# The opening of an attention phase, reordered: inputs, weights, banks and the first value products

**Trace summary.** How to read it: one execution, slowest core, us unless ns; L and a number is a source line. 1 busy time by engine, 2 the same in 40 slices (tenths; PEclk the granted TensorE clock), 3 DMA queues, 4 the chain that set the end, 5 groups by cost and what they waited for, 6 DMA issues and landing times. The chain is left out here.

```text
span 4888.5 us, 106176 instructions
## 1 busy us (share of the span) xinstructions
PE 4668.6 (96%) x41612; PEld 3256.8 (67%) x41612; DVE 3661.0 (75%) x6947; ACT 2855.8 (58%) x5313; POOL 1981.7 (41%) x2479
## 2 busy tenths in 40 slices
PE   6999999999999999999999989999999998999999
PEld 3667666667777777766666656666666666656666
DVE  4988888896666666679998867877787757846555
ACT  3889988989999899888888911111111113122111
POOL 1111111116777777741010057777777771200000
PEclk9999999999999999999999989999999999999999
DMA  2122221111121121211111142222222230132553
GB/s 88 51 65 60 58 65 58 54 43 57 52 57 52 47 55 55 55 48 49 56 51 44 34 109 56 60 48 60 60 52 60 52 51 31 36 117 99 200 201 150
DMA packets 220177, 329.26 MB, mean 67 GB/s; under 512 B 84257, under 2 KB 149025, under 8 KB 216481
## 3 DMA queue, kind: packets, MB, share of 16 engines
q1 hardware_dynamic: 170528, 295.83, 18.6%
q0 software_dynamic: 49152, 26.63, 4.0%
HBM read 201.80 MB, written 103.74 MB: 63 GB/s over the span
## 5 line engine op out<-in xcount | busy, mean ns | idle before, releaser
L473 DVE CUSTOM_DVE_ANT_0 sc<-ps,mb 128x1024 f32<-128x1024 f32 x1024 | 1246.0, 1221 | 485.4 <-PE ps L729 283.1
L386 ACT ACTIVATE pT<-ps 128x512 f32<-128x512 f32 x2048 | 1113.0, 598 | 232.2 <-PE ps L738 228.3
L926 ACT ACTIVATE x_hid<-x_ps,x_b 128x512 f32<-128x512 f32 x512 | 351.0, 687 | 1479.0 <-PE x_ps L917 1478.9
L378 ACT ACTIVATE sc<-sc,top 128x1024 f32<-128x1024 f32 x1024 | 1183.1, 1155 | 47.2 <-DVE top L473 43.4
L738 PEld LDWEIGHTS ps<-ident,sc 128*128 128x128 f32 x8192 | 897.0, 141 | 454.7 <-issue 435.4
L738 PE MATMUL ps<-ident,sc 128*128 128x128 f32 x8192 | 1108.7, 279 | 0.2 <-ACT pT L386 0.2
L1079 POOL DMA_INDIRECT m_G<-tab_scratch,m_arena x768 | 898.9, 1170 | 263.1 <-issue 226.7
L917 PE MATMUL x_ps<-x_xT,x_w 128*128 128x512 f32 x2048 | 926.8, 599 | 19.5 <-PEq L1441 10.5
L935 PE MATMUL x_ps<-x_w,x_hid 128*128 128x256 f32 x4096 | 937.2, 381 | 0.0
L935 PEld LDWEIGHTS x_ps<-x_w,x_hid 128*128 128x128 f32 x4096 | 765.7, 190 | 151.5 <-issue 59.9
L290 POOL TENSOR_SCALAR var<-mv 128x1 f32<-128x1 f32 x256 | 70.0, 274 | 1579.7 <-DVE mv L441 1579.0
(11 more groups left out here) (231 smaller groups left out, 4536.4 us busy)
## 6 DMA issues: line engine op xcount, KB each, us to landing
adjb<-in_adj SPq DMA_DIRECT2D x128, 512.0 KB
early_scratch<-x_y SPq DMA_DIRECT2D x92, 512.0 KB
l_early<-early_scratch SPq DMA_DIRECT2D x23, 2048.0 KB, 8.5
xb<-in_x SPq DMA_DIRECT2D x128, 128.0 KB, 4.0
qd<-qf SPq DMA_DIRECT2D x128, 128.0 KB
x_scratch<-xb SPq DMA_DIRECT2D x128, 128.0 KB
xnT_scratch<-xn2T SPq DMA_DIRECT2D x32, 512.0 KB, 4.7
x_xT<-xnT_scratch SPq DMA_DIRECT2D x32, 512.0 KB, 5.3
```

What stands on the lines that cost most here:

```text
L378: act.activation(sc[:, u % SCR, :], sc[:, u % SCR, :], ACT.Exp, bias=top[:, u % 16:u % 16 + 1], scale=-1.0, accum_out=den[:, u % 16:u % 16 ...
L386: act.activation(pT[:, u % PTR, half * 512:half * 512 + 512], ps[:, T0 + half, :], ACT.Copy).then_inc(s_pc, 1)
L473: dve.tensor_tensor_reduce(out=sc[:, u % SCR, :], in0=ps[:, at:at + 2, :].rearrange("p b n -> p (b n)"), in1=mb[:, T % 4, :], scale=1.0, s ...
L926: act.activation(self.hid[:, n % 2, f, :], self.ps[:, f % 2, :], ACT.Gelu, bias=self.b1[:, n % NE, f:f + 1]).then_inc(self.s_act, 1)
```

**Timings so far.**

- time, median of 3: 4886.45 us (4885.72 to 4892.64)
- time of the profiled execution: 4890.24 us
- its span in the profile: 4888.5 us
- TensorE busy over the span: 4668.6 us (96%)
- VectorE, ScalarE, GpSimd busy: 3661.0, 2855.8, 1981.7 us
- TensorE busy from 20 to 40, 40 to 60, 60 to 80 us: 10.97, 12.82, 12.69 us

**Computes.**

```python
x = x + gnn(layernorm(x), adj, Wq, bq, Wk, bk, Wv, bv, Wo, bo)    # 16 x 1024 x 256
# gnn: Q, K, V = projections of the normed x, 8 heads of 32
scores = einsum('bhnd,bhmd->bhnm', Q, K) * SCALE
scores = where(adj[:, None] == 0, -inf, scores)
out = einsum('bhnm,bhmd->bhnd', softmax(scores), V) @ Wo.T + bo
x = x + ffn(layernorm(x), W_gat, att_src, att_dst, ..., edge_index)
```

**Patch.** x and the adjacency are issued first on SyncE; the query and key weights and their biases go out on ScalarE's queue (semaphore `s_w`), the other weights on SyncE's behind x (`s_w2`). VectorE measures eight tiles in a row into arrays of their own, and GpSimd inverts the deviations in groups of four, four and three. The first eight transposes go through banks 0 to 3, the first six projections alternate between banks 4 and 5, and the first eight value products use several banks (bank 7 and 6 in the loop as before). Value products 2 to 7 stand behind the first scores. The edge segments and adjacency tiles 2 and 3 are issued behind the duplicates of q. The diff, cut:

```diff
-            for dst, src in ((wq, d.wqT), (wk, d.wkT), (wv, d.wvT), (wo, d.woT)):
-                sp.dma_start(dst[:, :, :], weights(src)).then_inc(s_w, 16)
...
+        GROUPS0 = ((0, 4), (4, 8), (8, LN_LEAD))
+        def bank_of_values(j):
+            return B6 if j % 2 == 0 or j >= V_LEAD else 3 if j == 1 else T0 + 1
+        def bank_of_norms(j):
+            return j % 4 if j < TN else B7
+        def bank_of_projection(n):
+            return T0 + n % 2 if n < KQ_LEAD else B7
...
         # block.sync
-            for j in range(4):
+            for j in range(TN):
                 load_x(j)
             load_adj(0)
             load_adj(1)
-            for j in range(4, X_LEAD):
+            for dst, src in ((wv, d.wvT), (wo, d.woT), (wgat, d.wgat)):
+                sp.dma_start(dst[:, :, :], weights(src)).then_inc(s_w2, 16)
...
+            for j in range(TN, X_LEAD):
                 load_x(j)
-            load_segment(0)
-            load_segment(1)
             sp.wait_ge(s_setup, 8)
             for n in range(NBSEG):
                 sp.dma_start(d.cells.rearrange("(b c) a -> b (c a)", b=P)[:, n * BSEG:(n + 1) * BSEG], kept[:, 0:BSEG]).then_inc(s_empty, 16)
+            for n in range(KQ_LEAD):
+                duplicate(n)
             load_adj(2)
             load_adj(3)
-            for n in range(KQ_LEAD):
-                duplicate(n)
+            load_segment(0)
+            load_segment(1)
...
         # block.gpsimd
+            pool.sem_inc(s_ready, 1)
...
             pool.memset(tab[:, :, :, :], 0.0).then_inc(s_ready, 1)
-            pool.wait_ge(s_w, 16 * 21)
-            for j in range(LN_LEAD + 1):
-                invert_deviation(0, j)
-                if j:
-                    add_bo(j - 1)
+            for a, b in GROUPS0:
+                pool.wait_ge(s_var[0], b)
+                pool.tensor_scalar(var0[:, a:b], mv0[:, a:b, 1], LN_EPS, None, ALU.add).then_inc(s_eps[0], b - a)
+                pool.wait_ge(s_eps[0], b)
+                pool.tensor_tensor(rstd0[:, a:b], var0[:, a:b], power[:, 0:b - a], ALU.pow).then_inc(s_rstd[0], b - a)
+            pool.wait_ge(s_w2, W2)
+            for j in range(LN_LEAD):
+                add_bo(j)
+            invert_deviation(0, LN_LEAD)
...
         # block.scalar
-            act.wait_ge(s_ready, 1)
-            act.wait_ge(s_w, 16 * 21)
-            act.wait_ge(s_bias, 1)
+            act.dma_start(wk[:, :, :], weights(d.wkT)).then_inc(s_w, 16)
+            act.dma_start(wq[:, :, :], weights(d.wqT)).then_inc(s_w, 16)
+            for g in range(2):
+                for n, b in enumerate((d.bq, d.bk)):
+                    act.dma_start(bqk[:, n, g:g + 1], b[g * P:(g + 1) * P].rearrange("(p a) -> p a", a=1)).then_inc(s_w, 16)
+                for to, at in ((0, 64), (64, 0)):
+                    act.dma_start(bqk[to:to + 64, 2, g:g + 1], d.bk[g * P + at:g * P + at + 64].rearrange("(p a) -> p a", a=1)).then_inc(s_w, 16)
+                    act.dma_start(wks[:, :, g * P + to:g * P + to + 64], weights(d.wkT)[:, :, g * P + at:g * P + at + 64]).then_inc(s_w, 16)
...
-            for j in range(LEAD):
+            for j in range(4):
                 take_xnT(j)
-                if j == 3:
-                    for n in range(4):
-                        take_projection(n)
-                if j == 7:
-                    for n in (4, 5):
-                        take_projection(n)
+            act.wait_ge(s_bias, 1)
+            for n in (0, 1):
+                take_projection(n)
+            for j in range(4, TN):
+                take_xnT(j)
+            for n in range(2, KQ_LEAD):
+                take_projection(n)
+            for j in range(TN, LEAD):
+                take_xnT(j)
...
         # block.vector
-            first_measure(0)
+            for j in range(TN):
+                first_measure(j)
+            for j in range(4):
+                first_norm(j)
+            dve.wait_ge(s_w, W)
+            link(dve.tensor_scalar(bqk[:, 0, :], bqk[:, 0, :], -SCALE, None, ALU.mult))
+            dve.sem_inc(s_bias, 1)
+            for j in range(4, TN):
+                first_norm(j)
             make_mask(0)
             make_mask(1)
-            for j in range(LN_LEAD):
-                first_norm(j)
-                first_measure(j + 1)
-                if j >= 3 and j - 3 < V_LEAD:
-                    take_values(j - 3)
+            for j in range(TN, LN_LEAD):
+                first_measure(j)
...
+            first_norm(TN)
+            first_norm(TN + 1)
+            dve.wait_ge(s_w2, W2)
+            take_values(0)
+            take_values(1)
+            first_norm(TN + 2)
+            first_measure(LN_LEAD)
+            dve.wait_ge(s_ready, 2)
             for T in range(TILES + 5):
                 for k in range(H):
                     u = H * T + k
                     if u < UNITS:
                         mask_and_maximum(u)
+                    if u == 1:
+                        for j in range(2, V_LEAD):
+                            take_values(j)
...
         # block.tensor
             pe.wait_ge(s_ready, 1)
-            pe.wait_ge(s_w, 16 * 21)
...
-            for j in range(LEAD):
-                if j:
-                    pe.wait_ge(s_xnT, j)
-                if j in (4, 8):
-                    pe.wait_ge(s_kqc, 4 if j == 4 else 6)
+            for j in range(4):
                 first_transposes(j)
-                if j < V_LEAD:
-                    if j:
-                        pe.wait_ge(s_vt, j)
-                    values(j)
-                if j == 3:
-                    for n in range(4):
-                        if n:
-                            pe.wait_ge(s_kqc, n)
-                        project(n)
-                if j == 7:
-                    project(4)
-                    pe.wait_ge(s_kqc, 5)
-                    project(5)
+            pe.wait_ge(s_w, W)
+            project(0)
+            project(1)
+            for j in range(4, TN):
+                pe.wait_ge(s_xnT, j - 3)
+                first_transposes(j)
+            for n in (2, 3):
+                pe.wait_ge(s_kqc, n - 1)
+                project(n)
+            pe.wait_ge(s_w2, W2)
+            values(0)
+            pe.wait_ge(s_xnT, TN)
+            values(1)
+            for n in (4, 5):
+                pe.wait_ge(s_kqc, n - 1)
+                project(n)
+            first_transposes(TN)
+            pe.wait_ge(s_xnT, TN + 1)
+            first_transposes(TN + 1)
+            pe.wait_ge(s_vt, 2)
             scores(0)
+            pe.wait_ge(s_kqc, KQ_LEAD)
+            for j in range(2, V_LEAD):
+                if j >= 4:
+                    pe.wait_ge(s_vt, j - 1)
+                values(j)
+            pe.wait_ge(s_vt, V_LEAD)
```

More of the change, by code:

```diff
@@ L105, in attention_phase @@
         stats, mv, var, rstd = sb("stats", [P, 2, 6]), sb("mv", [P, 2, 2]), sb("var", [P, 2]), sb("rstd", [P, 2])
-        power = sb("power", [P, 1])
+        power = sb("power", [P, 4])
+        stats0, mv0, var0, rstd0 = sb("stats0", [P, LN_LEAD, 6]), sb("mv0", [P, LN_LEAD, 2]), sb("var0", [P, LN_LEAD]), sb("rstd0", [P, LN_LEAD])
         xnT = sb("xnT", [P, 2, N])
@@ L133, in attention_phase @@
         T0, B6, B7 = 4, 6, 7
-        s_w, s_setup, s_ready, s_bias = (sem("s_" + n) for n in ("w", "setup", "ready", "bias"))
+        s_w, s_w2, s_setup, s_ready, s_bias = (sem("s_" + n) for n in ("w", "w2", "setup", "ready", "bias"))
+        W, W2 = 16 * 14, 16 * 7
         s_xin = [sem(f"s_xin{n}") for n in range(2 * TN)]
@@ L164, in segment_starts, with weights @@
             return [s for s in range(first, end) if (s - first) * TN // (end - first) == t]
+        GROUPS0 = ((0, 4), (4, 8), (8, LN_LEAD))
[5 more added lines that the diff above has]
+            return T0 + n % 2 if n < KQ_LEAD else B7
         def of_kq(n):
             return n // 8, ("k0", "q0", "k1", "q1")[n % 8 // 2], n % 2
+        def weights(src):
+            return src.rearrange("(c p) n -> p c n", p=P)
         @block.sync
         def _(sp):
-            def weights(src):
-                return src.rearrange("(c p) n -> p c n", p=P)
-            for dst, src in ((wq, d.wqT), (wk, d.wkT), (wv, d.wvT), (wo, d.woT)):
-                sp.dma_start(dst[:, :, :], weights(src)).then_inc(s_w, 16)
[L177 to L188, removed]
             def load_x(j):
@@ L230, in _ @@
             load_adj(1)
-            for j in range(4, X_LEAD):
+            for dst, src in ((wv, d.wvT), (wo, d.woT), (wgat, d.wgat)):
+                sp.dma_start(dst[:, :, :], weights(src)).then_inc(s_w2, 16)
+            for dst, src in ((bv, d.bv), (bo, d.bo)):
+                sp.dma_start(dst[:, :], src.rearrange("(a n) -> a n", a=1).to_broadcast([P, D])).then_inc(s_w2, 16)
+            for n, a in enumerate((d.att_src, d.att_dst)):
+                sp.dma_start(att[:, n, :], a.rearrange("h e -> (h e)").rearrange("(a n) -> a n", a=1)
+                             .to_broadcast([P, GC])).then_inc(s_w2, 16)
```

(46 more changed lines are left out.)

**After the run.** The edit saved 0.65% of the run time.

| | before | after |
|---|---|---|
| time, median of 4 | 4887.36 us (4885.72 to 4892.64) | 4855.15 us (4854.21 to 4856.66) |
| profiled execution, its span | 4890.24, 4888.5 us | 4855.54, 4853.8 us |
| first transpose on TensorE | 21.48 us | 15.10 us |
| first scores | 74.57 us | 36.05 us |
| first attention transposes | 80.55 us | 45.94 us |

The ratio of the times is 0.9935, 95% interval 0.9923 to 0.9947: 32.2 us less. In the two profiled executions the spans differ by 34.7 us, of which the stretch up to the first attention transposes has 34.6 and all the rest 0.1. The profiled execution of the kernel before lay 2.9 us above its median, which is why 34.7 stands beside 32.2.

A forecast was written before the change was run, and what follows sets the result against it. The prediction took waits to bound the opening and TensorE the attention loop. First scores some 37 us earlier, less about 4.5 us for value products and 1 us for edge segments: net 32 us, 4854 us, 8 in 10 between 4844 and 4864.

The forecast's parts named there:

- The opening is bound by waits and its gain reaches the end: Opening before the TensorE-bound attention loop: everything later starts behind it, so the gain at the first scores should reach the end.
- The first transpose at about 13.6 us: Start of the opening: GpSimd's last setup instruction ends at 12.05 us, then deviations and a norm precede the first transpose.
- The sum up to the first scores, 37 us: Opening: transposes, projections and two value products add up to first scores at about 37 us, some 37 us earlier.
- The table load, counted into the first four tiles: Opening: four transposes with their copies and ScalarE's table load last until 17.5 us.
- The second set of four transposes: Opening, behind projections 0 and 1: four more transposes, from 23 to 25.5 us.
- The last four projections: Opening: projections 2 to 5 at 1.98 us each, no longer separated by a copy, until 33.5 us.
- the first two projections: Opening: projections 0 and 1 at 3.55 and 1.98 us, until 23 us.
- The value products behind the first scores give back 4.5 us: Between first scores and attention transposes: two of six products hide under the maxima, four cost about 4.5 us more.
- About 1 us of waiting for the edge segments: Edge segments, now loaded behind the duplicates of q: perhaps 1 us of waiting, given back from the gain.

**Why the prediction was right.**

The forecast was 4854 us and 32 us of gain; measured were 4855.15 us and 32.2 us. That the two agree so closely is partly luck: errors in the terms cancelled, and the two profiled executions, in which the terms can be read, differ by 34.7 us. The main cause of the outcome is the end of the bank-by-bank hand-offs in the opening, where TensorE could not fill a bank before another engine had copied it out. With one bank for each kind of work put back alone the kernel took 4875.87 us, 20.7 us more; with separate banks alone in the old opening it took 4870.19 us, 17.0 us less than before.

**The opening is bound by waits and its gain reaches the end: right.** From the first attention transposes to the end the span has 4807.95 us before and 4807.86 after, so in these two executions the difference stands ahead of them. Over the traces of all eight kernels that rest lies between 4804.9 and 4808.6 us, so it is known to be unchanged to some 3 us only, and the agreement to a tenth of a microsecond is chance.

**The first transpose at about 13.6 us: it came at 15.10.** VectorE was done with its measures in time. GpSimd's setup ended at 13.05 instead of 12.05 us, and raising four deviations took 1.06 us, where one had taken 0.59. With all weights put back ahead of x, on one queue, the first transpose came at 20.29 us and the kernel took 4859.83 us, so the load order is 4.7 us of the gain.

**The sum up to the first scores, 37 us: they came at 36.05.** Three errors cancelled the late start and more. The table load, counted into the first four tiles, ran at 9.22 us, ahead of them, and the first projection started 2.9 us behind the first transpose instead of 3.9. The second set of four transposes took 1.6 us instead of 2.5. The last four projections took 6.9 us instead of 8.0, as two without a stop between them took 3.4 us up to the next work and not twice 1.98. On the other side the first two projections took 6.2 us up to the next transpose instead of 5.5, since the second was slow as well.

**The value products behind the first scores give back 4.5 us: 3.9 were given back** (9.89 us against 5.98 from the scores to the attention transposes). With products 2 to 7 put back ahead of the scores alone the kernel took 4855.49 us: the move gains and loses the same.

**About 1 us of waiting for the edge segments: there was none.** VectorE went from the first maximum to the segments at 38.55 us without a stop.

What the forecast left out, though its sum held it, is why seven of the eight value products took 2.07 us before. It set the new projections at 1.98 us each because a row had shown that, put four value products at about 4.5 us, some 1.1 us each, without a row, and named only waits as what is removed. So it had the right cause, the hand-offs, but only one of the two ways in which they cost time. The waits were also what kept the matmuls slow. In the old opening with additional transposes (of the identity, which nothing reads) ahead of TensorE's first work and in its idle times and every wait kept, a value product took 1.13 us and the kernel 4879.54 us, 7.3 us less. In the new opening with one bank for each kind of work, the one-bank version, filling the gaps alone gave 8.8 us back (4867.11 against 4875.87 us). The Trainium skill's page "TensorE: Matmul & The Clock Gate" describes such a case, in bf16 and going through several banks, in its section "A second HAM failure mode: psum-queue depth-cycling": frequent short idles of TensorE between groups of matmuls let its clock swing between half and full rate. The trace agrees, with one bank and in fp32: 2.08 us for a product with a stop of 0.52 us ahead of it, at a granted clock of 0.52, and 1.13 us with the stop filled. The same page of the Trainium skill says in its section "Loop structure matters more than you think", of a loop whose next matmuls follow immediately, that a copy out of PSUM by VectorE does not break TensorE's pace. In the one-bank version the next matmuls have to wait for the copy, and the products took 2.08 us.

Undone one at a time, the load order (4.7 us), the banks (20.7) and the moved products (0.3) add up to 25.7 of the 31.7 us between 4886.87 us, the kernel before as timed beside these runs, and 4855.15 us. The other 6 us lie with what was not tried alone (the order of the work, the deviations in groups and the table load ahead of the first transpose) or with parts that act together. The trace of the old opening with separate banks suggests the order, as about 0.56 us in most of its eight rounds went to the wait for that tile's own transpose; this is argued, not shown.

Some of the slow start is still there. In the new opening the first two projections took 6.38 us and each later pair 3.60, so by estimate some 3 us are left in TensorE's slow first matmuls. Additional transposes ahead of the first real one, which the old opening was given, were not tried in the new one.

**What to carry to other kernels.**

Where one engine fills a bank and another empties it, count the hand-off twice: once for the wait (mostly 0.5 to 0.8 us here, 1.44 us for a value product before) and once for what the wait does to the speed of TensorE's next work (a product of 1.13 us took 2.08). Separate banks took most of both away, in the new order of work and, from its first projections on, in the old one (17.0 us). Work moved behind the first step of a loop is not saved while that loop waits for it: look at the first step that needs it, not at the step that now starts earlier.

**What was not expected of the hardware.**

The granted clock of a stretch does not always show a slow TensorE. From 21.4 to 43.3 us of the kernel before it reads 1.00, while a value product takes 2.07 us and a projection 3.55; between 54.3 and 65.6 us it reads 0.58, with a product at the same 2.07. Two rows of its busy time by stretch:

```profile
30.70:38.60 7.90, 5.02 (x13) 3.27 (x12) 2.48 (x8) 0.77 (x2) 2.96 (x6) 1.00 0.04 16
...
54.30:65.60 11.30, 6.99 (x19) 4.72 (x18) 3.72 (x12) 1.15 (x3) 5.00 (x10) 0.58 0.00 1
```

Between 53.0 and 68.7 us of the one-bank version it reads 0.52 and agrees with the 2.08 us of its products. Full speed is 2.4 GHz and 0.5 is 1.2 GHz, so by their durations the matmuls of the early stretch ran at the lower level whatever that number says; the mean time of one known matmul is the better witness.

GpSimd's first instruction that is not a fill with a constant (the selection that makes the identity) comes at 9.28 us before and at 10.19 us after, with 8.24 and 9.15 us of idle time ahead of it for which the profile shows no other engine. Over the eight traces it comes between 8.74 and 10.39 us where all weights go out first on one queue and between 10.19 and 11.05 us where they do not; why it comes so late, and how much of this difference is the change's doing, stays open. With x ahead of the weights, this stretch and the setup behind it are what the opening now waits for.
